# Gate and up weights split in memory order, and weight loads that step over every eighth column

## The chip, the cores and the metric

The kernel runs on one core of a Trainium2 chip. The metric is the device time of one execution in microseconds (us); before the change the median of 3 runs is 453.31 us (452.69 to 453.35).

## What is computed

Four conditional layers are added to x one after the other; x holds 128 batches of 32 rows and 256 columns. The first two mix the 32 rows of a batch with a matrix chosen by an index of the batch. The third is a gated feed-forward layer (256 to 1024 to 256) with low-rank adapters of rank 16, one of 8 per batch, and the fourth a linear layer with adapters. Cut to the layers that the change touches:

```python
def _lora_linear(x, W, A, B, adapter_indices):
    base = jnp.einsum('bsd,df->bsf', x, W)
    lora = jnp.einsum('bsr,brf->bsf', jnp.einsum('bsd,bdr->bsr', x, A[adapter_indices]), B[adapter_indices])
    return base + lora
gate = _lora_linear(x, Wg, Ag, Bg, adapter_indices)
up = _lora_linear(x, Wu, Au, Bu, adapter_indices)
h = jax.nn.silu(gate) * up
return _lora_linear(h, Wd, Ad, Bd, adapter_indices)
...
x = x + _L0_cond_ref(x, itok_B_1_198, L0_cond_weights)
x = x + _L1_cond_ref(x, itok_B_0_7, L1_cond_weights, fside_8xS_0)
x = x + _L2_cond_ref(x, L2_cond_Wg, ..., L2_cond_Bd, itok_B_0_7)
x = x + _L3_cond_ref(x, L3_cond_W, L3_cond_A, L3_cond_Bm, L3_cond_scalings, itok_B_0_6)
```

## The kernel before

**Tiling.** The batches are dealt out to 8 blocks of 512 rows of x, so that a block needs at most two adapters of the third layer. Blocks 0 and 7 are written out, blocks 1 to 6 are a loop. Every f32 operand of a matmul is split into two f16 parts, hi (ScalarE, `half`, line 585) and lo (VectorE, `lo`: line 722 without a scale, line 723 with one), and a product is three matmuls (`three`, lines 394 to 396): hi by hi, lo by hi, hi by lo. A matmul reads the stationary operand in a load of its own (PEld in the profile), which can run beside the matmul before it.

**A block on TensorE.** `mix0` and `mix1` are the first two layers of the next block. `body` begins with the adapters' A (line 477, za), then the gate and up projections in 8 tiles m of 128 hidden columns: `dense(m)` is 12 matmuls of 512 columns with `wgu` as the weights, `lora(m)` two more with `bgu_blk`, the adapters' B of the block (lines 492 and 494). The first `lora` waits for `zg` and `zu`, which VectorE and ScalarE make from za; meanwhile TensorE does `dense(0)`, `dense(1)` and the adapters' A of stage 3 (`lora3`). `out3` of the block before stands behind tile 3, `mix0` of the next behind tile 5. ScalarE makes silu of the gate (line 663), VectorE multiplies it by up (`hf`, line 862), and both split the product into `hs`, which goes through the down projection (`wdd`) at the end of the block.

**Which columns a tile holds.** The down weights are read with 8 consecutive hidden rows to a partition (`wd.rearrange("(p m) n -> p m n", m=MF)`), so tile m of gate and up holds the hidden columns m, m + 8, m + 16 and so on. In the kernel before, the split puts them side by side: the view `cols` reads the f32 weights with a step of 8 elements (32 bytes) and the f16 tile is written packed.

**Splits of gate and up.** There are four tensors (two halves of the 256 inputs, gate and up) of 128x1024. ScalarE splits hi of all four in a row (`weights_hi`). VectorE splits lo in three portions (`up_lo`): tiles 0 and 1 between `x0_lo` and `x1_lo`, tiles 2 and 3 between `x2_lo` and `body`, tiles 4 to 7 behind the first `hf` of block 0. `dense` waits in block 0 for the portion that it needs (`s_uplo`).

**The adapters' B** of a block are gathered by POOL (`gather_b`, f32, 128x1024 for gate and up each), split hi by ScalarE (`b_hi`) and, for 32 partitions each, lo by VectorE (`b_lo`). For block j + 1 this stands near the end of block j, ahead of `x3f` and `x3s` (lines 926 and 722), on which `lora3` and, through VectorE's order, `zf` of the next block wait.

**Block 0's order.** VectorE deals out the batches, builds the mixing matrices (`diagonals0`, `diagonals1`), then `x0_lo`, on which `mix0` and POOL's gathers for block 1 (`next_gathers`) wait. Behind those eight gathers POOL scales and subtracts the down weights (`weights_lo`, lines 348 and 350).

Of the kernel before, what the change touches and what calls it, by code (L numbers as in the profile page):

```python
# [50 lines left out]
def build(nc, x, i0, i1, bias, i3, w0, w1, wg, wu, wd, ag, bg, au, bu, ad, bd, w3, a3, bm, scal, out):  # L51
# [10 lines left out]
    with ExitStack() as ctx:  # L62
        def sb(name, shape, dt=f32):
            return ctx.enter_context(nc.sbuf_tensor(name, shape, dt))

        def sem(name):
            return ctx.enter_context(nc.semaphore(name))
# [70 lines left out]
        wgu = sb("wgu", [P, 2, 2, KT, MF, P], f16)  # L138
# [12 lines left out]
        bgu_blk = sb("bgu_blk", [P, 2, MF, P], f16)  # L151
# [45 lines left out]
        s_hi, s_lo, s_uplo = sem("weights_hi"), sem("a_weights_lo"), sem("gate_up_weights_lo")  # L197
# [22 lines left out]
        def cols(ap):  # L220
            return ap.rearrange("p (c m) -> p m c", m=MF)
# [5 lines left out]
        SPLITS += [(f"wgu{k}", cols(wgu_raw[:, u, k, :]), wgu[:, 0, u, k], wgu[:, 1, u, k])  # L227
# [163 lines left out]
        def _(pe):  # L391
            def three(ps, whi, wlo, vhi, vlo, start, stop):

                nc.tensor.matmul(ps, whi, vhi, start=start, stop=False)  # L394
                nc.tensor.matmul(ps, wlo, vhi, start=False, stop=False)  # L395
                return nc.tensor.matmul(ps, whi, vlo, start=False, stop=stop)  # L396
# [73 lines left out]
            def body(j, first, last_block):  # L470
# [10 lines left out]
                def dense(m):  # L481
                    if first:
                        pe.wait_ge(s_uplo, 4 if m < 2 else 8 if m < 4 else 12)
                    for ps, u, free in ((gate_ps[m % 2], 0, silu_done), (up_ps[m % 2], 1, hf_done)):
                        if not first or m >= 2:
                            pe.wait_ge(free, 8 * j + m - 1)
                        for k in range(KT):
                            three(ps[:], wgu[:, 0, u, k, m], wgu[:, 1, u, k, m], x2s[:, 0, k], x2s[:, 1, k],
                                  k == 0, False)

                def lora(m):
                    nc.tensor.matmul(gate_ps[m % 2][:], bgu_blk[:, 0, m], zg[:], start=False, stop=True  # L492
                                     ).then_inc(pe_gate, 1)
                    nc.tensor.matmul(up_ps[m % 2][:], bgu_blk[:, 1, m], zu[:], start=False, stop=True  # L494
                                     ).then_inc(pe_up, 1)
# [87 lines left out]
        def _(act):  # L583
# [61 lines left out]
            def b_hi(b):  # L645

                act.wait_ge(s_bgot, 48 * (b + 1))
                for u in range(2):
                    half(bgu_blk[:, u], cols(bgu_got[:, u, :]), WS).then_inc(s_bhi, 1)
# [61 lines left out]
        def _(dve):  # L711
# [105 lines left out]
            def up_lo(m, n):  # L817

                for i, (_, src, hi, low) in enumerate(SPLITS[N_A:N_UP], N_A):
                    dve.wait_ge(s_hi, i + 1)  # L820
                    lo(low[:, m:n], src[:, m:n], hi[:, m:n], WS).then_inc(s_uplo, 1)

            def b_lo(b):

                for u, q in ((0, 3), (1, 1)):
                    part = slice(q * Q, (q + 1) * Q)
                    dve.wait_ge(s_bhi, 2 * b + u + 1)
                    lo(bgu_blk[part, u], cols(bgu_got[part, u, :]), bgu_blk[part, u], WS).then_inc(s_blo, 1)
# [18 lines left out]
            def body(j, first, last_block, ad0=None):  # L847
# [9 lines left out]
                for m in range(MF):  # L857
# [10 lines left out]
                    if m == 0 and first:  # L868
                        up_lo(4, MF)
# [12 lines left out]
                    if m == 5 and first:  # L882
                        dve.wait_ge(s_lo, N_A + 1)
                        pick(ad0, add, add_blk, s_dblk)
# [156 lines left out]
            diagonals1(0)  # L1041
            x0_lo(0, [0])
            x0_lo(0, [1])
            up_lo(0, 2)
# [4 lines left out]
            up_lo(2, 4)  # L1049
# [27 lines left out]
```

## Time and profile before

| | |
|---|---|
| median of 3 runs | 453.31 us |
| span of the profiled execution, first to last instruction | 451.5 us |
| median above that span | 1.8 us |
| TensorE busy | 398.9 us, 88% of the span |
| weight loads busy | 201.3 us, 45% |
| VectorE busy | 318.8 us, 71% |
| ScalarE busy | 195.1 us, 43% |
| POOL busy | 160.7 us, 36% |
| mean granted TensorE clock | 0.970 |

The profile is one execution; its own time is the span and what lies around it. "Busy" of TensorE counts records whose ends are modelled and which overlap, so the steps between starts say more than durations. "Idle before" of a group is the time for which the engine did nothing ahead of its instructions, with what ended it. The granted clock is a share of 2.4 GHz. VectorE is DVE in the rows, ScalarE ACT.

### The profile page before, as it was taken

The page shows a single profiled execution, that of the slowest core. Times are in us where ns is not written, and L with a number is a line of the kernel's source. Part 1 is how long each engine was busy: PE and PEld are TensorE (multiplying, and loading weights), DVE is VectorE, ACT ScalarE, POOL GpSimd, SP SyncE. Part 2 cuts the span into 40 slices and gives each one's busy share as a digit, 9 for nine tenths or more (in the row PEclk, how much of TensorE's full clock was granted, in tenths as well). Part 3 has the DMA queues.
Part 4 walks back from the last instruction along what each step waited for, and adds up shares of the span by engine and source line. Part 5 has one row for each costly group of instructions (what it writes and reads, how often), then busy time and mean ns, then how long its engine had stood idle before and what let it go on. Part 6 is the DMA issues. An engine that isn't in the chain of part 4 may idle for free.

```text
span 451.5 us, 6306 instructions
## 1 busy us (share of the span) xinstructions
PE 398.9 (88%) x2122; PEld 201.3 (45%) x2122; DVE 318.8 (71%) x651; ACT 195.1 (43%) x295; POOL 160.7 (36%) x175
## 2 busy tenths in 40 slices
PE   0048559899999999999999999999999999999993
PEld 0014234434554446544654465445554465446442
DVE  6787989986769666975688577767697569753521
ACT  0193416353443464345445345544434644453311
POOL 3375921374005630365016700661056303400402
PEclk9986959899999999999999999999999999999998
DMA  7840100031003110221004100411031102200101
GB/s 192 242 143 18 35 1 1 1 110 47 1 2 116 39 48 0 62 90 52 0 0 151 41 12 0 139 28 36 0 116 39 48 0 56 95 1 0 48 0 46
DMA packets 17299, 23.22 MB, mean 51 GB/s; under 512 B 10056, under 2 KB 12360, under 8 KB 17160
## 3 DMA queue, kind: packets, MB, share of 16 engines
q0 software_dynamic: 6688, 18.10, 12.9%
q1 hardware_dynamic: 1816, 3.54, 2.2%
q10 hardware_dynamic: 8784, 1.44, 1.9%
q8 instruction: 6, 0.10, 0.1%
q14 instruction: 5, 0.04, 0.0%
HBM read 18.88 MB, written 4.19 MB: 51 GB/s over the span
## 4 chain that ended last, share of the span: by engine, by line
PE 67%; DVE 18%; issue 5%; ACTq 4%; ACT 2%; DVEq 1%; POOL 1%
PE bank L394 19%; PE bank L396 19%; PE bank L395 19%; PE bank L538 3%; PE bank L492 3%; DVE diag L736 2%; ACTq L593 2%; DVE hf L862 2%; PE bank L494 2%; DVE hs L722 2%; DVE bgu_blk L723 2%; PE bank L477 1%; DVE diag L722 1%; DVE x2f L782 1%; DVE wgu L723 1%
## 5 line engine op out<-in xcount | busy, mean ns | idle before, releaser
L394 PE MATMUL bank<-x2s,wgu 128*128 128x512 f16 x256 | 97.4, 380 | 2.3 <-DVE hf L862 2.0
L396 PE MATMUL bank<-x2s,wgu 128*128 128x512 f16 x256 | 97.3, 380 | 0.0
L395 PE MATMUL bank<-x2s,wgu 128*128 128x512 f16 x256 | 97.3, 380 | 0.0
L663 ACT ACTIVATE silu<-bank 128x512 f32<-128x512 f32 x64 | 38.1, 595 | 114.5 <-PE bank L492 114.4
L862 DVE SCALAR_TENSOR_TENSOR hf<-bank,silu 128x512 f32<-128x512 f32 x64 | 44.1, 690 | 42.2 <-ACT silu L663 31.9
L366 POOL COPY rows_b_blk<-rows_b 128x1 uint32 (+1 forms) x7 | 3.9, 551 | 148.9 <-issue 148.9
L338 POOL DMA_INDIRECT out_x<-y,rows_out x31 | 31.3, 1009 | 57.4 <-ACT y L585 43.9
L394 PE MATMUL bank<-hs,wdd 128*128 128x512 f16 x128 | 48.6, 380 | 1.1 <-DVE x2f L782 0.9
L395 PE MATMUL bank<-hs,wdd 128*128 128x512 f16 x128 | 48.5, 379 | 0.0
L396 PE MATMUL bank<-hs,wdd 128*128 128x512 f16 x128 | 48.5, 379 | 0.0
L585 ACT ACTIVATE hs<-hf 128x512 f16<-128x512 f32 x64 | 39.9, 624 | 15.0 <-DVE hf L862 14.4
L722 DVE TENSOR_TENSOR hs<-hf,hs 128x512 f16<-128x512 f32 x64 | 43.7, 684 | 0.8
L723 DVE SCALAR_TENSOR_TENSOR bgu_blk<-bgu_got,bgu_blk 32x1024 f16<-32x1024 f32 x16 | 35.9, 2246 | 8.2 <-ACT bgu_blk L585 7.9
L394 PEld LDWEIGHTS bank<-x2s,wgu 128*128 128x128 f16 x256 | 25.1, 98 | 34.0 <-ACT silu L663 3.7
L396 PEld LDWEIGHTS bank<-x2s,wgu 128*128 128x128 f16 x256 | 25.1, 98 | 30.4 <-issue 0.3
L395 PEld LDWEIGHTS bank<-x2s,wgu 128*128 128x128 f16 x256 | 25.1, 98 | 27.9 <-issue 0.3
L492 PE MATMUL bank<-zg,bgu_blk 128*128 128x512 f16 x64 | 24.9, 390 | 12.2 <-DVE zu L722 10.0
L585 ACT ACTIVATE bgu_blk<-bgu_got 128x1024 f16<-128x1024 f32 x16 | 32.1, 2054 | 4.6 <-DMA bd_got<-in_L_cond_Bd,rows_b_blk 4.6
L312 POOL DMA_INDIRECT x<-in_x,rows_blk x28 | 30.4, 1085 | 8.5 <-issue 8.5
L312 POOL DMA_INDIRECT got<-in_L_cond_weights,rows_blk x28 | 27.4, 979 | 12.3 <-issue 6.4
L538 PE MATMUL bank<-hs,add_blk 128*128 128x512 f16 x128 | 29.1, 379 | 0.1
L585 ACT ACTIVATE x3s<-x3f 128x512 f16<-128x512 f32 x16 | 10.1, 629 | 39.3 <-DVE x3f L926 39.3
(200 smaller groups left out, 718.6 us busy)
## 6 DMA issues: line engine op xcount, KB each, us to landing
wgu_raw<-in_L_cond_Wg SPq DMA_DIRECT2D x2, 512.0 KB, 7.0
wgu_raw<-in_L_cond_Wu SPq DMA_DIRECT2D x2, 512.0 KB, 10.9
wd_raw<-in_L_cond_Wd SPq DMA_DIRECT2D x1, 1024.0 KB, 12.7
ad_raw<-in_L_cond_Ad ACTq DMA_DIRECT2D x1, 512.0 KB, 17.5
out_x<-y,rows_out POOLq DMA_INDIRECT x31, 2.4
got<-in_L_cond_weights,rows_blk POOLq DMA_INDIRECT x28, 2.4
x<-in_x,rows_blk POOLq DMA_INDIRECT x28, 2.8
y<-in_L_cond_W ACTq DMA_DIRECT2D x1, 256.0 KB, 5.4
```

Of the source, the lines that this page charges most:

```text
L312: nc.gpsimd.indirect_dma_start(out=got, out_offset=None, in_=table, in_offset=bass.IndirectOffsetOnAxis(ap=rows_of, axis=0)).then_inc(done ...
L338: nc.gpsimd.indirect_dma_start(out=out_rows, out_offset=bass.IndirectOffsetOnAxis(ap=rows_out[:, g:g + 1], axis=0), in_=y[:, g, :], in_off ...
L394: nc.tensor.matmul(ps, whi, vhi, start=start, stop=False)
L395: nc.tensor.matmul(ps, wlo, vhi, start=False, stop=False)
L396: return nc.tensor.matmul(ps, whi, vlo, start=False, stop=stop)
L492: nc.tensor.matmul(gate_ps[m % 2][:], bgu_blk[:, 0, m], zg[:], start=False, stop=True).then_inc(pe_gate, 1)
L538: last = nc.tensor.matmul(za_ps[:], add_blk[:, m].rearrange("p q s r -> p (q s r)"), hs[:, h, m], start=m + h == 0, stop=m + h == MF)
L585: return nc.scalar.activation(dst, src, ACT.Copy, scale=scale)
L663: nc.scalar.activation(silu[:, m % 2], gate_ps[m % 2][:], ACT.Silu, scale=INV).then_inc(silu_done, 1)
L722: return nc.vector.tensor_tensor(dst, src, hi, ALU.subtract)
L723: return nc.vector.scalar_tensor_tensor(dst, src, scale, hi, ALU.mult, ALU.subtract)
L862: nc.vector.scalar_tensor_tensor(hf[:, m % 2], up_ps[m % 2][:], INV, silu[:, m % 2], ALU.mult, ALU.mult).then_inc(hf_done, 1)
```

## The change

The hi and lo splits of gate and up, and of the adapters' B, read and write 1024 consecutive columns (`cols` is gone, `wgu` and `bgu_blk` have a flat last dimension). The weights of a tile are then every eighth f16 column of a row (`every(m)`), a step of 16 bytes, in `dense` (768 loads in the program's run) and `lora` (128 loads). Since a tile no longer is one stretch of the split, `up_lo` and its three portions go; `weights_lo(N_A, N_UP)` splits lo of all four tensors ahead of `x0_lo`, and `dense` in block 0 waits for that alone.

```diff
-        wgu = sb("wgu", [P, 2, 2, KT, MF, P], f16)
+        wgu = sb("wgu", [P, 2, 2, KT, FF], f16)
...
-        bgu_blk = sb("bgu_blk", [P, 2, MF, P], f16)
+        bgu_blk = sb("bgu_blk", [P, 2, FF], f16)
...
-        def cols(ap):
-            return ap.rearrange("p (c m) -> p m c", m=MF)
+        def every(m):
+            return slice(m, FF, MF)
...
-        SPLITS += [(f"wgu{k}", cols(wgu_raw[:, u, k, :]), wgu[:, 0, u, k], wgu[:, 1, u, k])
+        SPLITS += [(f"wgu{k}", wgu_raw[:, u, k, :], wgu[:, 0, u, k], wgu[:, 1, u, k])
                    for k in range(KT) for u in range(2)]
...
                 def dense(m):
                     if first:
-                        pe.wait_ge(s_uplo, 4 if m < 2 else 8 if m < 4 else 12)
+                        pe.wait_ge(s_lo, N_UP)
...
-                            three(ps[:], wgu[:, 0, u, k, m], wgu[:, 1, u, k, m], x2s[:, 0, k], x2s[:, 1, k],
+                            three(ps[:], wgu[:, 0, u, k, every(m)], wgu[:, 1, u, k, every(m)], x2s[:, 0, k], x2s[:, 1, k],
                                   k == 0, False)
...
-                    nc.tensor.matmul(gate_ps[m % 2][:], bgu_blk[:, 0, m], zg[:], start=False, stop=True
+                    nc.tensor.matmul(gate_ps[m % 2][:], bgu_blk[:, 0, every(m)], zg[:], start=False, stop=True
...
-                    half(bgu_blk[:, u], cols(bgu_got[:, u, :]), WS).then_inc(s_bhi, 1)
+                    half(bgu_blk[:, u], bgu_got[:, u, :], WS).then_inc(s_bhi, 1)
...
-            def up_lo(m, n):
-
-                for i, (_, src, hi, low) in enumerate(SPLITS[N_A:N_UP], N_A):
-                    dve.wait_ge(s_hi, i + 1)
-                    lo(low[:, m:n], src[:, m:n], hi[:, m:n], WS).then_inc(s_uplo, 1)
-
...
-                    lo(bgu_blk[part, u], cols(bgu_got[part, u, :]), bgu_blk[part, u], WS).then_inc(s_blo, 1)
+                    lo(bgu_blk[part, u], bgu_got[part, u, :], bgu_blk[part, u], WS).then_inc(s_blo, 1)
...
-                    if m == 0 and first:
-                        up_lo(4, MF)
...
             diagonals1(0)
+            weights_lo(N_A, N_UP)
             x0_lo(0, [0])
             x0_lo(0, [1])
-            up_lo(0, 2)
             x1_lo(0, [0])
             x1_lo(0, [1])
             x2_copy(0)
             x2_lo(0)
-            up_lo(2, 4)
             body(0, True, False, ad)
```

The order of VectorE in the start of block 0, before (bank6 and bank7 are the PSUM tiles of the mixing, bank4 is za):

```order
L722 TENSOR_TENSOR diag1<-mat1,diag1 32x4x32 x4
L722 TENSOR_TENSOR x0s<-x0,x0s 128x512 x2
L723 SCALAR_TENSOR_TENSOR wgu<-wgu_raw,wgu 128x256 x4
L723 SCALAR_TENSOR_TENSOR x1s<-bank6,x1s 128x512
L723 SCALAR_TENSOR_TENSOR x1s<-bank7,x1s 128x512
L782 SCALAR_TENSOR_TENSOR x2f<-bank6,bias_blk 128x512
L782 SCALAR_TENSOR_TENSOR x2f<-bank7,bias_blk 128x512
L722 TENSOR_TENSOR x2s<-x2f,x2s 128x512 x2
L723 SCALAR_TENSOR_TENSOR wgu<-wgu_raw,wgu 128x256 x4
L850 TENSOR_TENSOR zf<-bank4,mask2 128x512
L723 SCALAR_TENSOR_TENSOR bgu_blk<-bgu_got,bgu_blk 32x1024 x2
```

and with the change, at the same place:

```order
L722 TENSOR_TENSOR diag1<-mat1,diag1 32x4x32 x4
L723 SCALAR_TENSOR_TENSOR wgu<-wgu_raw,wgu 128x1024 x4
L722 TENSOR_TENSOR x0s<-x0,x0s 128x512 x2
L723 SCALAR_TENSOR_TENSOR x1s<-bank6,x1s 128x512
L723 SCALAR_TENSOR_TENSOR x1s<-bank7,x1s 128x512
L782 SCALAR_TENSOR_TENSOR x2f<-bank6,bias_blk 128x512
L782 SCALAR_TENSOR_TENSOR x2f<-bank7,bias_blk 128x512
L722 TENSOR_TENSOR x2s<-x2f,x2s 128x512 x2
L844 TENSOR_TENSOR zf<-bank4,mask2 128x512
L723 SCALAR_TENSOR_TENSOR bgu_blk<-bgu_got,bgu_blk 32x1024 x2
```

All four lo splits now stand ahead of x0s, and none between x2s and zf. Further on, VectorE's third portion behind the first hf, before (bank2 and bank3 hold up of the even and odd tiles):

```order
L722 TENSOR_TENSOR zu<-zf,zu 32x512
L862 SCALAR_TENSOR_TENSOR hf<-bank2,silu 128x512
L723 SCALAR_TENSOR_TENSOR wgu<-wgu_raw,wgu 128x512 x4
L862 SCALAR_TENSOR_TENSOR hf<-bank3,silu 128x512
L722 TENSOR_TENSOR hs<-hf,hs 128x512
L723 SCALAR_TENSOR_TENSOR add<-ad_raw,add 128x64x16
L862 SCALAR_TENSOR_TENSOR hf<-bank2,silu 128x512
```

and with the change:

```order
L722 TENSOR_TENSOR zu<-zf,zu 32x512
L856 SCALAR_TENSOR_TENSOR hf<-bank2,silu 128x512
L856 SCALAR_TENSOR_TENSOR hf<-bank3,silu 128x512
L722 TENSOR_TENSOR hs<-hf,hs 128x512
L723 SCALAR_TENSOR_TENSOR add<-ad_raw,add 128x64x16
L856 SCALAR_TENSOR_TENSOR hf<-bank2,silu 128x512
```

The portion of 128x512 is gone there. The order of TensorE, ScalarE, POOL and SP is the same in both.

## Rows read from the trace of the kernel before

**Rows 1.** The page's head.
```profile
span 451.5 us, 6306 instructions
```

**Rows 2.** Stretch of one middle block: its length, each engine's busy time, PEclk, DMA share, GB/s.
```profile
161.31:209.49 48.18, 47.66 (x260) 24.21 (x261) 34.72 (x67) 22.58 (x35) 17.36 (x19) 1.00 0.15 47
```

**Rows 3.** Costliest groups: busy, mean ns of one, idle before and its end.
```profile
L394 PE MATMUL bank<-x2s,wgu 128*128 128x512 f16 x256 | 97.4, 380 | 2.3 <-DVE hf L862 2.0
L492 PE MATMUL bank<-zg,bgu_blk 128*128 128x512 f16 x64 | 24.9, 390 | 12.2 <-DVE zu L722 10.0 <-issue 2.2
L394 PEld LDWEIGHTS bank<-x2s,wgu 128*128 128x128 f16 x256 | 25.1, 98 | 34.0 <-ACT silu L663 3.7 <-DVE hf L862 2.5 <-issue 0.3
```

**Rows 4.** Timeline, first and last of 24 dense matmuls: start, duration, engine, line.
```profile
202.43 0.38 PE L394 MATMUL bank<-x2s,wgu 128*128 128x512 f16 x1
202.43 0.10 PEld L395 LDWEIGHTS bank<-x2s,wgu 128*128 128x128 f16 x1
...
207.39 0.38 PE L396 MATMUL bank<-x2s,wgu 128*128 128x512 f16 x1
```

**Rows 5.** Timeline of mix1, 128 columns: first and last of 23 matmuls.
```profile
185.81 0.22 PE L395 MATMUL bank<-diag,x1s 128*128 128x128 f16 x1
...
187.04 0.22 PE L396 MATMUL bank<-diag,x1s 128*128 128x128 f16 x1
```

**Rows 6.** VectorE's groups by form: strided 512, packed 1024.
```profile
L723 DVE SCALAR_TENSOR_TENSOR wgu<-wgu_raw,wgu 128x512 f16<-128x512 f32 x4 | 4.0, 1068 | 0.0
...
L723 DVE SCALAR_TENSOR_TENSOR add<-ad_raw,add 128x1024 f16<-128x1024 f32 x1 | 1.2, 1215 | 0.0
```

**Rows 7.** The tile bgu_blk on VectorE: shortest, median and longest in ns, starts.
```profile
L723 DVE SCALAR_TENSOR_TENSOR bgu_blk<-bgu_got,bgu_blk x16: 1978/2004/5837, 47.9 to 390.5; 32x1024 f16<-32x1024 f32 x16
```

**Rows 8.** ScalarE's groups by form: strided 1024, packed 2048, packed 1024.
```profile
L585 ACT ACTIVATE bgu_blk<-bgu_got 128x1024 f16<-128x1024 f32 x16 | 32.1, 2054 | 4.6 <-DMA bd_got<-in_L_cond_Bd,rows_b_blk 4.6
...
L585 ACT ACTIVATE wdd<-wd_raw 128x2048 f16<-128x2048 f32 x1 | 1.9, 1909 | 0.0
...
L585 ACT ACTIVATE add<-ad_raw 128x1024 f16<-128x1024 f32 x1 | 1.1, 1056 | 0.0
```

**Rows 9.** Timeline of VectorE in block 0.
```profile
34.97 1.29 DVE L722 TENSOR_TENSOR x0s<-x,x0s 128x512 f16<-128x512 f32 x2
...
45.07 2.18 DVE L723 SCALAR_TENSOR_TENSOR wgu<-wgu_raw,wgu 128x256 f16<-128x256 f32 x4
47.17 0.68 DVE L850 TENSOR_TENSOR zf<-bank,mask 128x512 f32<-128x512 f32 x1
...
62.82 4.03 DVE L723 SCALAR_TENSOR_TENSOR wgu<-wgu_raw,wgu 128x512 f16<-128x512 f32 x4
...
69.10 0.68 DVE L862 SCALAR_TENSOR_TENSOR hf<-bank,silu 128x512 f32<-128x512 f32 x1
```

**Rows 10.** Timeline of TensorE in block 0.
```profile
44.70 1.12 PE L477 MATMUL bank<-x2s,agu_blk 128*128 128x512 f16 x4 [0.15 <-DVE x2s L722]
...
60.96 0.59 PE L492 MATMUL bank<-zg,bgu_blk 128*128 128x512 f16 x1 [9.96 <-DVE zu L722]
```

**Rows 11.** Timelines of VectorE and POOL, 47.9 to 61 us.
```profile
47.88 7.85 DVE L723 SCALAR_TENSOR_TENSOR bgu_blk<-bgu_got,bgu_blk 32x1024 f16<-32x1024 f32 x2
48.24 5.43 POOL L348 TENSOR_SCALAR wd_raw<-wd_raw 128x2048 f32<-128x2048 f32 x1
53.76 5.85 POOL L350 TENSOR_TENSOR wdd<-wd_raw,wdd 128x2048 f16<-128x2048 f32 x1
55.76 4.38 DVE L722 TENSOR_TENSOR zg<-zf,zg 32x512 f16<-32x512 f32 x1
```

**Rows 12.** Timeline of ScalarE, third tile of block 0.
```profile
68.00 0.60 ACT L663 ACTIVATE silu<-bank 128x512 f32<-128x512 f32 x1 [4.31 <-PE bank L492]
```

**Rows 13.** Timeline of VectorE in a middle block.
```profile
196.51 4.03 DVE L723 SCALAR_TENSOR_TENSOR bgu_blk<-bgu_got,bgu_blk 32x1024 f16<-32x1024 f32 x2 [1.42 <-ACT bgu_blk L585]
...
202.57 0.68 DVE L926 SCALAR_TENSOR_TENSOR x3f<-bank,x2f 128x512 f32<-128x512 f32 x1
```

More of the change, by code:

```diff
@@ L196, in build @@
         s_w1, s_w1s = sem("w1_loaded"), sem("w1_masked")
-        s_hi, s_lo, s_uplo = sem("weights_hi"), sem("a_weights_lo"), sem("gate_up_weights_lo")
+        s_hi, s_lo = sem("weights_hi"), sem("weights_lo")
         s_scaled, s_lo_pool = sem("weights_scaled"), sem("down_and_stage3_weights_lo")
@@ L487, in dense @@
                         for k in range(KT):
-                            three(ps[:], wgu[:, 0, u, k, m], wgu[:, 1, u, k, m], x2s[:, 0, k], x2s[:, 1, k],
+                            three(ps[:], wgu[:, 0, u, k, every(m)], wgu[:, 1, u, k, every(m)], x2s[:, 0, k], x2s[:, 1, k],
                                   k == 0, False)
                 def lora(m):
-                    nc.tensor.matmul(gate_ps[m % 2][:], bgu_blk[:, 0, m], zg[:], start=False, stop=True
+                    nc.tensor.matmul(gate_ps[m % 2][:], bgu_blk[:, 0, every(m)], zg[:], start=False, stop=True
                                      ).then_inc(pe_gate, 1)
-                    nc.tensor.matmul(up_ps[m % 2][:], bgu_blk[:, 1, m], zu[:], start=False, stop=True
+                    nc.tensor.matmul(up_ps[m % 2][:], bgu_blk[:, 1, every(m)], zu[:], start=False, stop=True
                                      ).then_inc(pe_up, 1)
@@ L882, in body @@
                     if m == 5 and first:
-                        dve.wait_ge(s_lo, N_A + 1)
+                        dve.wait_ge(s_lo, N_UP + 1)
                         pick(ad0, add, add_blk, s_dblk)
```

## The prediction

> **What bounds the kernel now.** I read the stretches first. A block in the middle lasts 48.18 us and TensorE is busy for 47.66 of them at a granted clock of 1.00, the 2.4 GHz level [rows 1, 2]. So from the second block on nearly every TensorE start counts, and what VectorE or ScalarE saves can only be had where TensorE waits. The costliest groups show where: the adapter matmul of line 492 waits 12.2 us in all, 10.0 of them once, in block 0, for zu, and 2.2 in six later blocks [rows 3]. The printed idle counts from a modelled end 0.16 us behind the time when the next matmul could start, so the seven later gaps are worth about 2.2 + 7 x 0.16 = 3.3 us.
>
> Next, the step from matmul to matmul. The first 24 dense matmuls of a block start between 202.43 and 207.39: 23 steps of 215.7 ns, and the load of the next weights starts with the matmul before it [rows 4]. So a load has 215.7 ns before it delays anything. With 128 columns, 22 steps between 185.81 and 187.04 take 55.9 ns each, every one with its own load [rows 5]. A load of 128 packed columns therefore needs at most 55.9 ns; its record of 98 ns [rows 3] overlaps its neighbours.
>
> **The strided loads** are what the change adds: 8 x 96 dense loads and 8 x 16 adapter loads, 896 in all, take every eighth f16 column, 16 bytes apart. No row shows a strided weight load. What the trace has are strided reads of f32, 32 bytes apart, by two other engines. VectorE's split takes 1068 ns for 512 elements and 1978 for 1024, a slope of 1.78 ns an element; packed, 1024 take 1215 [rows 6, 7]. ScalarE takes 1909 ns for 2048 packed and 1056 for 1024, so 0.83 an element and 203 fixed; strided, 1024 take 2054, which leaves (2054 - 203) / 1024 = 1.81 [rows 8]. Packed, the engines differ; stepping, both pay 1.8 ns. That looks like the price of an access that gets one element out of its place in memory, not like cycles of an engine. If a weight load pays it too, 128 columns take 128 x 1.8 = 230 ns, and with the 2.3 ns that a packed step has over 128 columns at 2.4 GHz (53.3 ns), 233: **17 ns more than the cover of 215.7**.
>
> The bounds: below, nothing, because a load that is already covered can't give time back; above, the whole record of 98 grows by 230 - 53 and nothing overlaps, 275 ns, 59 over the cover. I take 233, the nearest reading: the rows step 32 bytes and the loads only 16, but in both every element is taken far from its neighbour. By the rows alone 16 bytes might also cost half of 1.8, 115 ns, and nothing. The Trainium skill (Advanced Engine Details and Errata, SBUF Cachelines) puts the border at lines of 16 bytes, of which at least two hits are needed for full speed; by it a step of 16 bytes is as bad as one of 32, and the loads are slowed. The rows at 32 bytes agree; none shows 16.
>
> In blocks 1 to 7 that is 784 loads x 17 ns = 13.3 us. A strided load behind a short matmul is covered less: the first dense matmul behind stage 3's (seven times) and behind the mixing of the next block (six) follows a matmul of 256 columns, half of 215.7, so 13 x (233 - 108 - 17) ns = 1.4 us more. Block 0 I leave out: its dense loads lie ahead of the 10.0 us wait or beside a VectorE that is later than TensorE. **Sum of the loads: +14.7 us.**
>
> **The splits in block 0.** In the order of VectorE the four 128x1024 lo splits now stand ahead of x0_lo. At 1.13 us each from start to start (1215 ns less the 0.08 by which records overlap) they move x0_lo from 34.97 to 39.5, and mix0, x1, x2 and POOL's gathers, which wait for x0_lo, with it: +4.5. ScalarE's hi parts, halved, are done before that. The up_lo between x2_lo and zf goes (45.07 to 47.17, 2.1 us [rows 9]), but zf also waits for the fourth matmul of line 477, which ends at 45.82 [rows 10], so only 1.3 comes back: zf at 50.4 instead of 47.17.
>
> Behind zf stands a second obstacle. While POOL scales and subtracts the down weights (48.24 to 53.67, 53.76 to 59.61), VectorE's two bgu_blk splits take 7.85 us instead of 2 x 1.98, and zg 4.38 instead of the 0.68 of its like [rows 11]. The first split takes 5.84 of that [rows 7] and ends at 53.72, just after POOL's scaling; zg ends at 60.14, just after the subtraction. The engines exclude each other there, and zu, which TensorE waits for at 60.96, comes out behind both POOL ops. POOL's ops start after gathers that wait for x0_lo, so they move by 4.5 too. Each split shrinks from 1.98 to about 1.2, and only one of them stood between the two POOL ops, so zu comes 4.5 - 0.8 = 3.7 later, and the first line-492 matmul at about 64.6. Behind it the last up_lo goes (62.82, 4.03 us). That looks large, but ScalarE's silu of the third tile ends at 68.60 [rows 12] and VectorE's hf follows at 69.10 [rows 9]: only 0.5 is saved before the wait for that silu takes over. From there to the end of block 0 VectorE works without a break, so I carry **+3.2** out of block 0. Bounds: -5.7 if zg and zu get in ahead of POOL altogether (TensorE then goes straight on behind 4 matmuls of line 477 and 24 dense ones, 44.70 + 28 x 0.2157 + 4.5 = 55.2), and +4.5.
>
> **The adapter's B in the other blocks.** In the middle block the two strided bgu_blk splits hold VectorE from 196.51 to 200.54; the first x3f follows, and the second starts at 202.57 [rows 13], though the down matmul that it needs ended at about 201.75. Packed, ScalarE's hi takes 2 x 1.06 instead of 2 x 2.05 and VectorE's lo 2 x 1.2 instead of 4.0, so the second x3f starts when its matmul ends, and zf, zg and zu, and with them line 492, come 0.8 earlier. The largest gap is 0.55 + 0.16 = 0.71, so the gaps close: **-3.3**, bounded by 0 and -3.3. The slower dense loads ahead of line 492 cover it as well (24 x 17 ns = 0.4 us). In the last block nothing of this exists. Next to be late is nobody but TensorE itself.
>
> Sum: +14.7 + 3.2 - 3.3 = +14.6 us on a span of 451.5; the time around the span, 1.8 us up to the median of 453.31, is not touched. Forecast **468 us**, 3.2% slower.
>
> **The rivals.**
> 1. *The loads stay covered, the rest cancels.* If a stepping load costs only twice its 55.9 ns, as in ScalarE's records (2054 against 1056, 1.95 times), it takes 109 and is covered; then +3.2 - 3.3 leaves 453. The Trainium skill (TensorE: Matmul & The Clock Gate, Weight-path perf modes) describes a fast weight load that reads four chunks of 32 columns at once, packed or strided; as a mechanism here, four streams of 32 x 1.8 ns make 58, covered too. For it: 55.9 ns for 128 columns is fast. Against: 53.3 of them are one column a cycle at 2.4 GHz, so one stream explains the rows as well, and the common 1.8 ns speaks for memory. Chance 0.15.
> 2. *The loads stay covered and POOL loses its turn: faster.* The mechanism is the order in which VectorE and POOL get through at about 53 to 59. If zg and zu go in one turn between POOL's scaling and its subtraction, zu is done at about 60.1, 0.8 ahead of before, and hf gains its 0.5; with -3.3 this gives 453.3 - 4.6 = 449. It decides at whether zu is issued before POOL's subtraction takes the turn. Against it: in the trace zg, issued right behind a split, had to wait out the whole subtraction [rows 11]. If both ops get ahead of all POOL work it is -5.7 - 3.3, some 444. Chance 0.22.
> 3. *The loads overlap nothing,* 275 ns: 784 x 59 ns = 46 and the rest, 500 us; values between it and the forecast belong here. For it: the load reads beside a matmul that reads too. Against: contiguous loads overlap fully [rows 5]. Chance 0.13.
> 4. *Covered loads, block 0 costs the whole 4.5 and the gaps give back only part:* 453.3 + 4.5 and -3.3 to 0, 454.5 to 458. Chance 0.08.
>
> **How the numbers follow.** The forecast, with loads between some 222 and 247 ns (460 to 480), has 0.42. A difference under 0.2% (0.9 us) can hardly be told from none. Slower by more: forecast, rivals 3 and 4, 0.42 + 0.13 + 0.08 = 0.63. Within: rival 1, 0.15. Faster: rival 2, 0.22. The likeliest time is 468. The range runs from 449, rival 2's own value, to 482, above the forecast's upper end; outside lie most of rival 3 and rival 2's lower tail, under 0.2 together. The forecast's own range is 460 to 480.
>
> **What the profile after would show.** The loads: the steps between dense matmuls, 233 ns instead of 215.7, and a middle block of some 49.8 us instead of 48.18, with TensorE still busy throughout. If the steps stay at 215.7, rivals 1, 2 or 4 hold and the sum loses 14.7. Packed splits: bgu_blk near 1.06 on ScalarE and 1.2 on VectorE. Block 0: x0_lo at 39.5, the first line-492 matmul near 64.6, no idle at line 492 in later blocks. A first line-492 matmul before 61 would prove the account of POOL's turn wrong. Steps above 247 ns would mean that the price is not the 1.8 ns of the other engines.

## The result, and the profile after

The changed kernel takes **445.77 us** (median of 4 runs, 445.24 to 446.85) beside 453.00 us for the kernel before (4 runs of the same comparison, 452.32 to 453.35). The ratio is 0.9853 with a 95% interval of 0.9825 to 0.988: **7.2 us faster**, where 468 was forecast and 449 was the lower end of the range. The profiled execution took 446.1 us with a span of 444.3.

From the page of the kernel after, the head and the costliest groups that answer to [rows 1, 3]:

```profile
span 444.3 us, 6298 instructions
...
L394 PE MATMUL bank<-x2s,wgu 128*128 128x512 f16 x256 | 97.5, 381 | 1.8 <-DVE hf L856 1.5
...
L394 PEld LDWEIGHTS bank<-x2s,wgu 128*128 128x128 f16 x256 | 36.7, 144 | 22.7 <-ACT silu L663 3.4
...
L492 PE MATMUL bank<-zg,bgu_blk 128*128 128x512 f16 x64 | 24.8, 387 | 2.9 <-issue 2.9
```

The record of a dense load grew from 98 to 144 ns, so the loads did become slower. The matmuls did not: 97.4 and 97.5 us. The idle time of line 492 fell from 12.2 us to 2.9. That page names "issue" as its end, but the instructions below show zu finishing just ahead of it.

The span can be cut at the first matmul of line 477 in each block. The stretches of the kernel before are block 0, blocks 1 to 6, the last block, and the first 7 us behind the long wait of line 492:

```profile
44.70:104.87 60.17, 47.52 (x226) 23.18 (x227) 56.06 (x87) 24.67 (x35) 31.69 (x20) 0.89 0.11 31
104.87:393.78 288.91, 285.98 (x1561) 145.11 (x1560) 208.49 (x402) 136.04 (x211) 97.72 (x102) 1.00 0.15 47
...
393.78:451.50 57.72, 50.58 (x267) 25.63 (x265) 21.73 (x35) 18.04 (x35) 7.83 (x8) 0.97 0.06 19
...
60.96:68.00 7.04, 7.04 (x26) 3.84 (x27) 5.79 (x8) 1.83 (x4) 0.00 (x0) 0.67 0.01 2
```

and the same stretches after:

```profile
49.57:101.41 51.84, 45.30 (x226) 26.48 (x227) 45.12 (x80) 21.38 (x35) 30.23 (x21) 0.97 0.13 38
101.41:386.74 285.33, 285.04 (x1562) 175.86 (x1561) 199.43 (x402) 123.65 (x210) 94.42 (x102) 1.00 0.15 48
386.74:444.30 57.56, 50.46 (x267) 30.79 (x265) 21.13 (x34) 17.97 (x34) 7.84 (x8) 0.97 0.06 19
...
58.79:65.01 6.22, 6.22 (x26) 4.27 (x27) 4.77 (x4) 1.83 (x3) 4.46 (x2) 0.76 0.01 3
```

These lengths add up to the difference of the two profiled executions. Block 0 starts 4.87 us later (44.70 to 49.57) and is 8.33 shorter, blocks 1 to 6 are 3.58 shorter, the last block 0.16: 4.87 - 8.33 - 3.58 - 0.16 = -7.20, the difference of the spans. Out of block 0 comes -3.46 (104.87 to 101.41), where the prediction carried +3.2. Of the later start, 1.16 us lie ahead of everything that was changed: VectorE is done with the mixing matrices at 36.13 instead of 34.97. The profiled runs with the changed order further down get there anywhere between 34.94 and 36.43, so this part differs from execution to execution and is not the change's, and block 0's own gain may be up to 1.16 us larger than 3.46.

TensorE's timeline after, the first line-492 matmul and the first and last of 24 dense matmuls of a middle block, beside [rows 4, 10]:

```profile
58.79 0.62 PE L492 MATMUL bank<-zg,bgu_blk 128*128 128x512 f16 x1 [2.92 <-issue]
...
149.91 0.38 PE L394 MATMUL bank<-x2s,wgu 128*128 128x512 f16 x1
...
154.87 0.38 PE L396 MATMUL bank<-x2s,wgu 128*128 128x512 f16 x1
```

23 steps in 4.96 us are 215.7 ns, as before. VectorE's timeline in block 0, beside [rows 9, 11]:

```profile
36.13 4.63 DVE L723 SCALAR_TENSOR_TENSOR wgu<-wgu_raw,wgu 128x1024 f16<-128x1024 f32 x4
40.68 1.29 DVE L722 TENSOR_TENSOR x0s<-x,x0s 128x512 f16<-128x512 f32 x2
...
50.73 0.69 DVE L844 TENSOR_TENSOR zf<-bank,mask 128x512 f32<-128x512 f32 x1 [0.70 <-PE bank L477]
51.45 2.47 DVE L723 SCALAR_TENSOR_TENSOR bgu_blk<-bgu_got,bgu_blk 32x1024 f16<-32x1024 f32 x2
54.08 3.90 DVE L722 TENSOR_TENSOR zg<-zf,zg 32x512 f16<-32x512 f32 x1 [0.16 <-ACT zu L585]
58.01 0.68 DVE L722 TENSOR_TENSOR zu<-zf,zu 32x512 f16<-32x512 f32 x1
...
60.93 0.69 DVE L856 SCALAR_TENSOR_TENSOR hf<-bank,silu 128x512 f32<-128x512 f32 x1 [0.16 <-ACT silu L663]
61.59 2.30 DVE L722 TENSOR_TENSOR hs<-hf,hs 128x512 f16<-128x512 f32 x1
...
65.64 0.69 DVE L856 SCALAR_TENSOR_TENSOR hf<-bank,silu 128x512 f32<-128x512 f32 x1 [0.62 <-ACT silu L663]
```

and POOL's, the scaling and the subtraction of the down weights:

```profile
53.52 5.65 POOL L348 TENSOR_SCALAR wd_raw<-wd_raw 128x2048 f32<-128x2048 f32 x1
59.25 4.09 POOL L350 TENSOR_TENSOR wdd<-wd_raw,wdd 128x2048 f16<-128x2048 f32 x1
```

Both bgu_blk splits are done at 53.92, when POOL's scaling has hardly begun. zg is held by the scaling, but zu goes through at 58.01, **before** the subtraction at 59.25. In the kernel before, zg waited out the subtraction and zu came behind it [rows 11].

Where do the 3.46 us come from? Line 492 starts 2.17 earlier (60.96 to 58.79). The stretch from there to the silu of the third tile is 0.82 shorter (7.04 to 6.22), with a mean granted clock of 0.76 instead of 0.67 (between the levels of 1.2 and 2.4 GHz), after TensorE had stood idle for 2.92 us instead of 9.96. The hf behind that silu came 1.10 late before (68.00 to 69.10, behind the last up_lo) and comes 0.63 behind it after, 0.47 less. The sum is 2.17 + 0.82 + 0.47 = 3.46, and the hf of the third tile stands at 65.64 instead of 69.10. From it to the start of block 1 both kernels take 35.77 us.

### The profile page after: what moved, and what is told of

Same layout as the page of the kernel before. It is cut to its first block, busy times and chain, and to the rows that moved or that the text cites. A ratio compares the mean times of both kernels' runs of the same rounds, so it can differ in the third digit from the quotient of the medians.

```text
span 444.3 us, 6298 instructions
## 1 busy us (share of the span) xinstructions
PE 395.3 (89%) x2122; PEld 240.0 (54%) x2122; DVE 300.6 (68%) x643; ACT 175.4 (39%) x295; POOL 155.0 (35%) x175
## 3 DMA queue, kind: packets, MB, share of 16 engines
q10 hardware_dynamic: 8784, 1.44, 1.8%
## 4 chain that ended last, share of the span: by engine, by line
PE 81%; DVE 8%; ACTq 5%; issue 3%; ACT 1%; POOL 1%; DVEq 0%
PE bank L394 23%; PE bank L395 22%; PE bank L396 22%; PE bank L538 5%; PE bank L492 3%; PE bank L494 3%; ACTq L593 3%; DVE diag L722 2%; PE bank L477 2%; DVE diag L736 1%; DVE wgu L723 1%; PE bank L553 1%; POOL out_x L338 1%; DVE hf L856 1%; DVE hs L722 1%
## 5 line engine op out<-in xcount | busy, mean ns | idle before, releaser
L394 PE MATMUL bank<-x2s,wgu 128*128 128x512 f16 x256 | 97.5, 381 | 1.8 <-DVE hf L856 1.5
L338 POOL DMA_INDIRECT out_x<-y,rows_out x31 | 33.5, 1080 | 58.4 <-ACT y L585 44.9
L394 PE MATMUL bank<-hs,wdd 128*128 128x512 f16 x128 | 48.6, 380 | 0.6 <-DVE x2f L782 0.6
L394 PEld LDWEIGHTS bank<-x2s,wgu 128*128 128x128 f16 x256 | 36.7, 144 | 22.7 <-ACT silu L663 3.4
L396 PEld LDWEIGHTS bank<-x2s,wgu 128*128 128x128 f16 x256 | 36.8, 144 | 18.5
L395 PEld LDWEIGHTS bank<-x2s,wgu 128*128 128x128 f16 x256 | 36.9, 144 | 16.8
L722 DVE TENSOR_TENSOR hs<-hf,hs 128x512 f16<-128x512 f32 x64 | 45.3, 708 | 0.8
L312 POOL DMA_INDIRECT got<-in_L_cond_weights,rows_blk x28 | 29.0, 1034 | 12.3 <-issue 6.4
L312 POOL DMA_INDIRECT x<-in_x,rows_blk x28 | 28.9, 1031 | 8.5 <-issue 8.5
L494 PE MATMUL bank<-zu,bgu_blk 128*128 128x512 f16 x64 | 24.8, 387 | 0.0
L918 DVE SCALAR_TENSOR_TENSOR x3f<-bank,x2f 128x512 f32<-128x512 f32 x16 | 11.1, 691 | 19.9 <-PE bank L553 19.7
```

Of the source, the lines that this page charges most:

```text
L312: nc.gpsimd.indirect_dma_start(out=got, out_offset=None, in_=table, in_offset=bass.IndirectOffsetOnAxis(ap=rows_of, axis=0)).then_inc(done ...
L338: nc.gpsimd.indirect_dma_start(out=out_rows, out_offset=bass.IndirectOffsetOnAxis(ap=rows_out[:, g:g + 1], axis=0), in_=y[:, g, :], in_off ...
L494: nc.tensor.matmul(up_ps[m % 2][:], bgu_blk[:, 1, every(m)], zu[:], start=False, stop=True).then_inc(pe_up, 1)
L722: return nc.vector.tensor_tensor(dst, src, hi, ALU.subtract)
```

## The experiments

The prediction failed in two places, so the runs test two theories. **Loads:** a stepping load of 128 columns takes some 60 ns and is covered; the rival is the forecast's 233 ns. **Block 0:** POOL's scaling and subtraction set when zu is done, and the change lets zu through ahead of the subtraction; the rival is that VectorE's own queue sets it.

### Only the loads step

The kernel before, its splits untouched; the addresses of the loads alone change.

```diff
+        def weights(ap, m, first=False):
+            return ap[:, m] if first else ap.rearrange("p m c -> p (m c)")[:, m:FF:MF]
...
-                            three(ps[:], wgu[:, 0, u, k, m], wgu[:, 1, u, k, m], x2s[:, 0, k], x2s[:, 1, k],
+                            three(ps[:], weights(wgu[:, 0, u, k], m, first), weights(wgu[:, 1, u, k], m, first), x2s[:, 0, k], x2s[:, 1, k],
...
-                    nc.tensor.matmul(gate_ps[m % 2][:], bgu_blk[:, 0, m], zg[:], start=False, stop=True
+                    nc.tensor.matmul(gate_ps[m % 2][:], weights(bgu_blk[:, 0], m), zg[:], start=False, stop=True
...
```

> The kernel before with its splits untouched; only the addresses of the weight loads change: the 672 dense loads of blocks 1 to 7 and all 128 line-492 and line-494 loads step over every eighth f16 column. The columns that a tile gets are then wrong ones, so gate and up are computed from permuted columns; work and waits are the same. Theory (a stepping load of 128 columns needs 60 ns and is covered by 215.7): no change, 451 to 453.5 us, dense steps 215.7 ns, load records 143 to 145, idle of line 492 about 12 us as before. Rival (the forecast's 233 ns a load): 672 x 17 ns more, some 464 us.

Measured: 452.26 us (12 runs) beside 451.79 (23 runs), ratio 1.001, interval 0.9993 to 1.0028. From the page, the matmul's group, its loads (672 of 768 step) and line 492, which is line 495 here:

```profile
L397 PE MATMUL bank<-x2s,wgu 128*128 128x512 f16 x256 | 97.4, 381 | 2.3 <-DVE hf L865 2.0
...
L397 PEld LDWEIGHTS bank<-x2s,wgu 128*128 128x128 f16 x256 | 35.3, 138 | 24.3 <-ACT silu L666 3.4
...
L495 PE MATMUL bank<-zg,bgu_blk 128*128 128x512 f16 x64 | 25.0, 390 | 11.4 <-DVE zu L725 9.4
```

800 stepping loads cost nothing that can be measured (by the interval at most 0.28%, 1.3 us); the forecast's price would have put the time near 464. The gain must therefore come from the splits, their length and their places in VectorE's order.

### What a stepping load costs

The changed kernel with ten bursts of 24 matmuls on a tile of ones, ahead of block 0. Each matmul has its own load, of every first, second, 4th, 8th or 16th f16 column, and 128 or 256 columns are moved.

```diff
+            def probe(step, n, count):
+                for _ in range(count):
+                    nc.tensor.matmul(gate_ps[0][:, 0:n], one16[:, 0:step * P:step],
+                                     vals[:].rearrange("p n c -> p (n c)")[:, 0:n], start=True, stop=True)
...
+            for n in (P, 2 * P):
+                for step in (1, 2, 4, 8, 16):
+                    probe(step, n, 24)
```

> The changed kernel with ten bursts of 24 further matmuls each ahead of block 0's body, on ones: 128 columns moved, then 256, each with loads that step over 1, 2, 4, 8 and 16 f16 columns. Theory A (a stepping load costs TensorE two of its cycles a column): with 128 columns moved the matmuls step by 56 ns up to some step of the load and by about 107 ns from there on, 8 included; with 256 moved all step by 109 ns. The forecast on record (1.8 ns a column) asks for 233 ns at step 8 with both. If four streams load at once, all steps stay at 56 and 109. The time is about 17 us longer than that of the changed kernel, by the bursts.

The stretches of the five bursts that move 128 columns, steps of 1, 2, 4, 8 and 16 columns, each from its first start to its last, 23 steps (the first number behind the stretch is its length; the counts take in neighbours that reach in):

```profile
48.17:49.45 1.28, 1.28 (x23) 1.28 (x23) 1.00 0.35 97
49.51:50.79 1.28, 1.28 (x26) 1.28 (x24) 1.00 0.31 58
50.85:52.13 1.28, 1.28 (x26) 1.28 (x24) 1.00 0.39 112
52.19:53.57 1.38, 1.38 (x26) 1.38 (x25) 1.00 0.37 113
53.63:55.07 1.44, 1.44 (x27) 1.44 (x26) 1.00 0.00 0
```

1.28 / 23 is 55.7 ns, 1.38 / 23 is 60.0, and 1.44 / 23 is 62.6. With 256 columns moved all five steps take 109 ns. So a load of every eighth column needs 60.0 ns, 4.3 more than a packed one shows here, and neither 233 nor the 107 of this run's own theory. Less the 2.3 ns that the prediction counted as a step's overhead, 57.7 ns remain, which is 32 x 1.80. So the price of 1.8 ns an element can stand if four columns are paid at a time and not one behind the other. That is a reading and not shown: no run counts the columns that are read at once, and at a step of 32 bytes, that of the two other engines, (62.6 - 2.3) / 32 gives 1.88. The Trainium skill (TensorE: Matmul & The Clock Gate, Weight-path perf modes) describes a load that reads four chunks of 32 columns at once, and this measurement agrees with it. Up to a step of 4 columns, 8 bytes, no loss shows beside the 55.7 ns of the matmul. The border that the Trainium skill names (Advanced Engine Details and Errata, SBUF Cachelines: lines of 16 bytes, two hits wanted) fits too: 8 bytes are free, 16 are not, and 32 are little worse. The record of a load is no measure: at a step of 8 columns it reads 143 ns here, while the loads follow each other every 60.0.

### Loads that step, with splits that write in steps

The kernel before; the splits read with a step of 32 bytes, as before, and now also write with one of 16, so that the memory order and all 896 loads are those of the change.

```diff
-        SPLITS += [(f"wgu{k}", cols(wgu_raw[:, u, k, :]), wgu[:, 0, u, k], wgu[:, 1, u, k])
+        SPLITS += [(f"wgu{k}", cols(wgu_raw[:, u, k, :]), cols(wgu[:, 0, u, k]), cols(wgu[:, 1, u, k]))
...
-                    half(bgu_blk[:, u], cols(bgu_got[:, u, :]), WS).then_inc(s_bhi, 1)
+                    half(cols(bgu_blk[:, u]), cols(bgu_got[:, u, :]), WS).then_inc(s_bhi, 1)
...
```

> The kernel before, all splits still read with the step of 32 bytes, but their results written with a step of 16 bytes to memory order, so that all 896 loads step; portions and their places stay. Theory A: dense matmuls step by 215.7 ns, records of loads near 143 ns, and the time is that of before or, where writing with a step slows the splits further, up to 3 us more: 452.5 to 456. By the forecast on record: 233 ns steps, 467.

Measured: 547.68 us, ratio 1.2102 (1.2067 to 1.2137). The expected price of the splits was far off, and as a test of the loads this run is spoilt. Its tile bgu_blk, ScalarE and VectorE, beside [rows 7, 8]:

```profile
L588 ACT ACTIVATE bgu_blk<-bgu_got x16: 4797/5048/5192, 55.2 to 474.8; 128x1024 f16<-128x1024 f32 x16
L726 DVE SCALAR_TENSOR_TENSOR bgu_blk<-bgu_got,bgu_blk x16: 4784/4874/7948, 61.5 to 480.2; 32x1024 f16<-32x1024 f32 x16
```

Stepping on both sides costs 5 us per 1024 elements, 2.5 times the stepping read alone (2.05 and 2.00), on both engines. The middle blocks grow to some 58 us through these splits, while the dense matmuls still step by 215.7 ns where the granted clock is 1.00. The run with untouched splits, above, settles what this one could not.

### Only the adapters' B

The kernel before with the change's lines for `bgu_blk` alone (splits and 128 loads).

```diff
...
-                    half(bgu_blk[:, u], cols(bgu_got[:, u, :]), WS).then_inc(s_bhi, 1)
+                    half(bgu_blk[:, u], bgu_got[:, u, :], WS).then_inc(s_bhi, 1)
...
-                    lo(bgu_blk[part, u], cols(bgu_got[part, u, :]), bgu_blk[part, u], WS).then_inc(s_blo, 1)
+                    lo(bgu_blk[part, u], bgu_got[part, u, :], bgu_blk[part, u], WS).then_inc(s_blo, 1)
```

> The kernel before with the adapters' B alone split in memory order and its 128 loads stepping; gate and up stay as before. Theory A (stepping loads are covered; in blocks 1 to 6 the gain comes from the shorter B splits alone): the blocks from 1 on take 47.5 us and the gaps at line 492 are gone, worth about 3.7 us there; block 0 differs by at most 2 us either way, so 447.5 to 451. Rival B (the gain in the later blocks comes from gate and up, or only from both together): block periods stay at 48.0 to 48.6, time 452 to 454.

Measured: 450.3 us, median of 4 runs between 444.27 and 451.41, too wide for a ratio. So it ran once more:

> The kernel before with only the adapters' B in memory order, once more in five rounds, since the first runs lay between 444.3 and 451.4. Theory (the gaps at line 492 close, block 0 stays as long as before): 3.3 us less than the kernel before, 448.5 to 450 us. Rival (the B splits in memory order also let zu out earlier in block 0 and its end with it): 445 to 447 us.

Measured: 447.31 us (6 runs, 445.00 to 450.18) beside 451.79, ratio 0.9893, interval 0.9857 to 0.993. The median lies between the two ranges, in neither. Blocks 1 to 6 of its profiled run, to be held against the 288.91 us above:

```profile
102.66:388.43 285.77, 285.03 (x1562) 149.91 (x1561) 199.56 (x402) 123.43 (x210) 93.95 (x101) 1.00 0.15 47
```

That is 3.14 less, and in the first run's profile 285.74, 3.17 less: the gaps at line 492 close by what the prediction said. Block 0 is as long as before in both profiles (60.38 and 60.05 beside 60.17), but not because nothing was gained in it. The first matmul of the down projection (`wdd`) stands 48.03 and 47.63 us behind the start of block 0 instead of 49.37, so 1.3 to 1.7 us were gained up to there. Then the granted clock took them back. The 24 matmuls from there to the next adapter matmul, in the kernel before and in the first profile of this one:

```profile
94.07:99.26 5.19, 5.19 (x25) 2.36 (x25) 4.29 (x12) 2.44 (x4) 3.76 (x5) 1.00 0.48 159
...
91.68:98.49 6.81, 6.81 (x24) 2.75 (x25) 5.87 (x15) 3.13 (x5) 5.08 (x6) 0.76 0.34 117
```

Same matmuls, 1.6 us more at a mean granted clock of 0.76 instead of 1.00: the first seven step by some 0.43 us, the lower level. In the kernel after they take 5.19 too. So the profiles don't refute this run's rival, and they don't show it either: of the ten times of this kernel, the four up to 446.59 us came with a mean granted clock of 0.976 to 0.983 and the six from 448.04 on with 0.968 to 0.972, and both profiles are among the six. What block 0 does in the four stays open.

Block 0 starts at 42.28 in this profile and at 44.05 in the other one of the same kernel, beside 44.70 before. The profiled runs differ there ahead of all that was edited, so the profiles are compared by stretch and not by span.

### Only gate and up

The changed kernel with `bgu_blk` split as before: the four lo splits ahead of x0_lo, no portions.

```diff
...
-                    lo(bgu_blk[part, u], bgu_got[part, u, :], bgu_blk[part, u], WS).then_inc(s_blo, 1)
+                    lo(bgu_blk[part, u], cols(bgu_got[part, u, :]), bgu_blk[part, u], WS).then_inc(s_blo, 1)
```

> The changed kernel with the adapters' B split into packed tiles as before; only gate and up are in memory order, split ahead of x0_lo, with 768 stepping loads. Theory A: block periods as before, 48.0 to 48.6, steps of dense matmuls 215.7 ns; what it gains or loses lies in block 0, between 3 us faster and 3 us slower than before, 450 to 456. Rival B: block periods of 47.5 here. By the forecast on record (233 ns a load) it would be 465.

Measured: 450.91 us (10 runs) beside 452.45, ratio 0.998, interval 0.9957 to 1.0003. Block 0 starts at 48.49 and block 1 at 104.64, so the start is given back but hardly more (-0.23 beside 104.87); blocks 1 to 6 take 287.33, 1.58 less, 47.9 each and so just under the 48.0 to 48.6 of theory A. In VectorE's and POOL's timelines zu goes at 58.60, ahead of the subtraction at 59.84, as with the whole change. Line 492 follows at 59.39, 0.60 later than with the whole change: the two bgu_blk splits take 4.15 us instead of 2.47, but VectorE had come to the gate and up splits at 34.95 and so 1.18 earlier. The rest of what is missing to -3.46 is again the granted clock. From line 492 to the silu of the third tile 7.33 us pass instead of 6.22 (0.64 instead of 0.76), and the 24 matmuls at the start of the down projection take

```profile
92.33:99.03 6.70, 6.70 (x24) 2.76 (x25) 5.46 (x15) 3.95 (x5) 4.97 (x6) 0.77 0.39 124
```

instead of 5.19: 0.60 + 1.11 + 1.51 = 3.22 of the 3.23 between -0.23 and -3.46. At the first matmul of the down projection this kernel was still 1.74 ahead of the one before (92.33 and 94.07). Of the 1.58, 0.92 lies in block 1 alone (47.64 instead of 48.56), where line 492 waits 0.55 before and not here; VectorE probably caught up while TensorE was slow. So gate and up alone let zu out ahead of the subtraction, too. How much time each half is worth in block 0 these profiles can't say.

### POOL's turn, put off

The changed kernel, and then the kernel before, with one wait more: POOL takes the down weights only behind zu of block 0.

```diff
                 if first:
+                    pool.wait_ge(zlo_done, 2)
                     weights_lo()
```

> The changed kernel with one wait more: POOL scales and subtracts the down weights only when zg and zu of block 0 are done. Theory C (zg's wait for POOL is what still holds the first line-492 matmul in the changed kernel): zg takes 0.7 us instead of 3.9 and the first line-492 matmul comes at about 55.7 instead of 58.8, right behind the dense matmuls; POOL's two ops then fall on VectorE's next splits and give part of it back, so 442.5 to 446. Rival D (something other than POOL stretches zg): the first line-492 matmul stays near 58.8.

Measured: 443.2 us beside 451.59, ratio 0.981 (0.9772 to 0.9849). zg takes 0.68, zu follows at 55.27, and line 492 waits no more. VectorE's next instructions, with POOL's scaling at 56.04 for 5.40 and its subtraction at 61.52 for 4.11:

```profile
57.23 1.29 DVE L857 SCALAR_TENSOR_TENSOR hf<-bank,silu 128x512 f32<-128x512 f32 x2 [1.28 <-PE bank L495]
58.62 1.64 DVE L723 TENSOR_TENSOR hs<-hf,hs 128x512 f16<-128x512 f32 x1
...
62.16 4.02 DVE L723 TENSOR_TENSOR hs<-hf,hs 128x512 f16<-128x512 f32 x1
```

Block 0 is 50.66 us long instead of 51.84: 1.2 gained of the 2.9 us wait, since now two hs are held. The interval overlaps that of the changed kernel (0.9825 to 0.988), so this gain rests on two profiles.

> The kernel before, with one wait more: POOL scales and subtracts the down weights only behind zu of block 0. Theory (in the kernel before it is POOL's scaling and subtraction alone that hold the first line-492 matmul until 60.96): the two bgu_blk splits take 2 x 1.98 from 47.9, zg and zu 0.68 each behind them, so the first line-492 matmul starts at about 53.4, 7.5 us earlier. Of this the end of block 0 gains only a part, since the 4 us of VectorE's third wgu portion then lie beside POOL's scaling: 446 to 450 us. Rival (VectorE's own order, not POOL, sets zu): the first line-492 matmul stays later than 57 and the time within 1 us of the kernel before.

Measured in the kernel before: 450.55 us (12 runs) beside 451.79, ratio 0.9972 (0.9956 to 0.9987). VectorE there:

```profile
51.89 0.68 DVE L723 TENSOR_TENSOR zu<-zf,zu 32x512 f16<-32x512 f32 x1
53.92 0.69 DVE L863 SCALAR_TENSOR_TENSOR hf<-bank,silu 128x512 f32<-128x512 f32 x1 [1.35 <-ACT silu L664]
54.53 9.37 DVE L724 SCALAR_TENSOR_TENSOR wgu<-wgu_raw,wgu 128x512 f16<-128x512 f32 x4
```

The first line-492 matmul starts at 52.67, with 2.44 us of idle time instead of 9.96. So the wait that looked like VectorE's (it is zu that ends it) was POOL's. But 7.5 us there (60.96 - 52.67, less the 0.77 by which block 0 starts earlier in this run) buy 1.2 in the median and 2.2 in the length of block 0 (58.00 instead of 60.17): the third wgu portion now lies beside both POOL operations and takes 9.37 us instead of 4.03. That the change takes the portions away is probably what makes an earlier zu worth more; no run takes away the portions alone. The theory's place was right and its 446 to 450 us just too hopeful.

### A better order

Three more orders of the changed kernel. First x0_lo ahead, with two of the lo splits behind x0_lo and two behind x2_lo:

```diff
             diagonals1(0)
-            weights_lo(N_A, N_UP)
             x0_lo(0, [0])
             x0_lo(0, [1])
+            weights_lo(N_A, N_A + 2)
...
             x2_lo(0)
+            weights_lo(N_A + 2, N_UP)
```

> The changed kernel with x0_lo ahead of the gate and up splits: two of these stand behind x0_lo, two behind x2_lo. By the forecast's account of the early splits, mix0 starts 4.5 us earlier (about 36 to 37), and zf about 3 us earlier than in the changed kernel. POOL's gathers move with x0_lo, so its scaling may again catch the B splits: with theory C the first line-492 matmul lies between 53 and 61 according to who gets the turn, time 440 to 447.

Measured: 441.32 us, ratio 0.9764 (0.9726 to 0.9802). Line 477 starts at 45.81 instead of 49.57, line 492 at 56.51, block 1 at 99.33 instead of 101.41. Second, POOL's scaling ahead of its eight gathers:

```diff
                 if first:
+                    wd_scale()
...
-                    nc.gpsimd.tensor_scalar(src, src, WS, None, ALU.mult).then_inc(s_scaled, 1)
+                    if n:
+                        nc.gpsimd.tensor_scalar(src, src, WS, None, ALU.mult).then_inc(s_scaled, 1)
```

> The changed kernel with POOL's scaling of the down weights moved ahead of its eight gathers, into the stretch in which VectorE mostly waits; the subtraction stays behind the gathers. Theory C: zg is not held by the scaling; the first line-492 matmul comes at 55.5 to 56.5, and the subtraction at about 58 holds one VectorE split. Time 442 to 445. Rival D: 58.8 and no change in time.

Measured: 443.35 us, ratio 0.9816 (0.9779 to 0.9853). Line 492 does not wait here either, but the subtraction holds VectorE's split of `add` for 5.27 us instead of 1.21: as good as the late POOL, no better. Third, x0_lo first and POOL late, both diffs above together:

> The order of the run with x0_lo first together with POOL's down weights behind zg and zu. By theory C both gains add in the first part of block 0: the first line-492 matmul at about 52 to 53. POOL's two ops then hold VectorE's splits behind it, by up to 5 us, so the time lies between 438 and 446; if it is at the upper end, VectorE's chain from the first hf to the end of block 0 is the bound there, and not TensorE.

Measured: **438.95 us**, ratio 0.9723 (0.9667 to 0.9778), 12.6 us below the 451.59 of the kernel before in that comparison. As a ratio to the kernel before it beats the changed kernel too, whose interval (0.9825 to 0.988) comes from another comparison. Its zu at 50.09 and the hs that still pay for POOL (scaling at 50.86, subtraction at 56.34 for 4.12):

```profile
50.09 0.68 DVE L723 TENSOR_TENSOR zu<-zf,zu 32x512 f16<-32x512 f32 x1
...
53.85 1.24 DVE L723 TENSOR_TENSOR hs<-hf,hs 128x512 f16<-128x512 f32 x1
...
57.39 3.62 DVE L723 TENSOR_TENSOR hs<-hf,hs 128x512 f16<-128x512 f32 x1
```

## Why the prediction was wrong, step by step

**The strided loads, +14.7: wrong, and the largest error.** "If a weight load pays it too, 128 columns take 128 x 1.8 = 230 ns" is the step that failed. Such a load takes 60.0 ns and not 233, far under the cover of 215.7, and costs 0 (ratio 1.001 with 800 such loads). Rival 1's second mechanism, four streams with 58 ns, gives that number, at a chance of 0.15 for the whole rival. The prediction held against it that 55.9 ns for 128 columns is one column a cycle, which one stream explains as well; that ruled nothing out, and the record of the load, 98 ns, could not tell either.

**Block 0, +3.2: wrong sign.** The price of the four splits was right: x0_lo came at 40.68, 4.55 behind 36.13, for 4.5 forecast. That zf came at 50.73 for 50.4 is luck. 1.16 of it is the lateness ahead of any changed instruction, so the change moved zf by 2.40 and not by 3.2; from x0_lo to line 477 it took 8.89 us instead of 9.73, which no term had. The step that failed is "only one of them stood between the two POOL ops, so zu comes 4.5 - 0.8 = 3.7 later". It carried the order of the kernel before into new times. By the prediction's own numbers POOL's scaling moved by 4.5, to 52.7, while zf moved by 3.2 and the splits took 1.2 each from 51.1, so the first was done before the scaling began and the second was under way. Then only zg and zu remain for POOL to hold, zg pays for the scaling, and zu goes before the subtraction. That is the point from which rival 2 decides, and it fell to rival 2: line 492 at 58.79 instead of 64.6, before 61, which the prediction had named as the sign that its account of POOL's turn is wrong. Rival 2 had sized its start at 0.8 us earlier; it was 2.17, and a further 0.82 came with the higher clock behind a shorter idle time, which no case had. The 0.5 us behind the last up_lo was right (0.47).

**The adapter's B in later blocks, -3.3: right.** Blocks 1 to 6 are 3.58 us shorter with the whole change and 3.14 to 3.17 with the B alone, where line 492 no longer waits in a later block. Its splits take 1.04 us on ScalarE (1.06 forecast) and 1.22 on VectorE (1.2), from this view of the tile after:

```profile
L585 ACT ACTIVATE bgu_blk<-bgu_got x16: 1039/1042/1059, 49.2 to 380.2; 128x1024 f16<-128x1024 f32 x16
L723 DVE SCALAR_TENSOR_TENSOR bgu_blk<-bgu_got,bgu_blk x16: 1215/1218/1222, 51.4 to 381.6; 32x1024 f16<-32x1024 f32 x16
```

**The sum.** 0 - 3.46 - 3.58 - 0.16 is -7.20 instead of +14.6. Rival 2 was the case, and its -4.6 was 2.6 short: 1.4 at line 492, 0.8 behind it by the clock, 0.4 in the later blocks. The range ended at that rival's own value, and so left out its better half.

## What to carry to other kernels

Give a reordered piece its new times on every engine that it shares a resource with, and ask again who comes first; the order in the old trace says nothing about the order that the new times make. A price per element that two engines show doesn't transfer to a third as long as it is open how many elements that one takes at once; a burst of short instructions measures it. Strided access is cheapest where a long instruction covers it: here 896 loads took it at no cost from splits that paid 0.8 to 1 us each for it. And before two profiles are said to differ by the change, put the granted clock beside each stretch: here 1.5 to 1.6 us of it hid what half of the change had gained.

## What the runs showed of the hardware

- Stepping on both the read side (32 bytes) and the write side (16 bytes) costs ScalarE and VectorE 5 us per 1024 elements (4991 and 5183 ns mean), against 2.05 and 2.00 with a packed write. Why it is this much was not tried.
- POOL's two operations hold VectorE differently. Taking 0.68 us of work off the end of the held instruction, the scaling let it through 1.9 us before the end of its own record: at 57.30 in the kernel after, where the record ends at 59.17, at 59.58 (61.44) with POOL late, and at 54.41 (56.26) in the fastest kernel. With gate and up alone the record lasts 6.49 us instead of 5.4 to 5.65, and it is 1.9 again (57.89 and 59.76). The subtraction held to 0.13 us before its end in the first three (63.21, 65.50 and 60.33 against 63.34, 65.63 and 60.46). So the prediction's reading that the first split ended "just after POOL's scaling" was a coincidence: 53.72 less its 1.98 is 51.74, which is also 1.9 ahead of the scaling's end at 53.67.
- TensorE's granted clock fell to its lower level (1.2 GHz) at different places of block 0, each time after TensorE had waited, and the place sets what that costs. Behind the wait at line 492 the 26 matmuls to the third silu took 7.04 us after 9.96 us of idle time and 6.22 after 2.92. Near the end of the block it fell over the start of the down projection in the three profiles with half of the change, after waits of 1.34 us for hs and 0.59 for x2f, and cost 1.5 to 1.6 us. In the kernel before it fell over the mixing ahead of it (0.79 from 86.10 to 94.07) and cost nothing, since TensorE then still waited 0.59 us for x2f. In the kernel after, with the same waits of 1.34 and 0.59, it stayed at 1.00. Why was not tried.
- The holding hits only some instructions. hf, which reads PSUM, took 0.69 us beside the subtraction (at 60.93), and hs, which has all operands in SBUF, 2.30 directly behind it. The Trainium skill (SBUF — State Buffer, SBUF: two separate sides) says that a VectorE instruction with two inputs in SBUF and a POOL operation that reads SBUF exclude each other, for the whole instruction of the first. The pair hf and hs and the subtraction agree; the scaling, which let go 1.9 us before its record ends, does not. Which of VectorE's operands decides it was not taken apart.
